# A selective scan with two layer norms: state copies move to GpSimd, the first u to VectorE, and the tail's row arithmetic is rearranged

**Profile.** How to read it: one execution, slowest core, us unless ns; L and a number is a source line. 1 busy time by engine, 2 the same in 40 slices (tenths; PEclk the granted TensorE clock), 3 DMA queues, 4 the chain that set the end, 5 groups by cost and what they waited for, 6 DMA issues and landing times.

```text
span 1209.2 us, 28580 instructions; the slowest of 8 cores (1205.6 to 1209.2 us)
## 1 busy us (share of the span) xinstructions
PE 920.1 (76%) x8919; PEld 595.6 (49%) x9076; DVE 1154.5 (95%) x606; ACT 977.6 (81%) x1719; POOL 944.1 (78%) x686
## 2 busy tenths in 40 slices
PE   4466566756689998767679998767669999688992
PEld 1344444544455555445455555544445555455551
DVE  1999999999999999999999999999999999999966
ACT  1677777777787799999878899998878789999945
POOL 2999788786997677689998777678999667679940
PEclk9588988899899998888899999888899999899996
DMA  8599989977786696545587698545596767458986
GB/s 116 94 138 127 161 132 115 142 122 122 142 147 141 146 168 107 90 101 136 110 175 175 138 162 143 76 107 105 117 177 166 154 128 141 77 127 219 196 181 176
DMA packets 370722, 166.25 MB, mean 137 GB/s; under 512 B 336896, under 2 KB 354656, under 8 KB 369040
## 3 DMA queue, kind: packets, MB, share of 16 engines
q1 hardware_dynamic: 349936, 132.47, 58.5%
q0 software_dynamic: 20640, 31.96, 16.1%
HBM read 83.55 MB, written 25.23 MB: 90 GB/s over the span
## 4 chain that ended last, share of the span: by engine, by line
DVE 27%; issue 21%; ACT 20%; PE 15%; POOL 8%; DMA 6%; SPq 3%; ACTq 1%; DVEq 0%; POOLq 0%
DVE h L1698 27%; ACT dae_x L1300 10%; ACT dae_x L1298 5%; PE pa L970 4%; PE pb L1050 3%; POOL r_b L819 3%; DMA hT<-h 3%; POOL g L718 2%; DMA c_dtw<-dtw 2%; PE pb L949 2%; PE pb L932 1%; SPq L573 1%; POOL r_b L833 1%; PE pa L1150 1%; PE pb L890 1%
## 5 line engine op out<-in xcount | busy, mean ns | idle before, releaser
L1698 DVE TENSOR_TENSOR_SCAN h<-dae_x,pa 128x1024 bf16<-128x1024 f32 x512 | 1116.6, 2262 | 8.7 <-ACT dae_x L1300 4.2
L718 POOL TENSOR_TENSOR g<-h,C_rep 128x1024 bf16<-128x1024 bf16 x294 | 623.4, 2127 | 171.6 <-DVE h L1698 163.2
L970 PE MATMUL pa<-diagB,uT 128*128 128x128 bf16 x4096 | 364.0, 231 | 233.6 <-DVE h L1698 226.8
L1298 ACT ACTIVATE dae_x<-delta,c_A 128x512 f32<-128x512 bf16 x512 | 367.0, 717 | 154.9 <-DVE h L1698 153.5
L970 PEld LDWEIGHTS pa<-diagB,uT 128*128 128x128 bf16 x4096 | 269.0, 102 | 398.4 <-issue 383.8
L1300 ACT ACTIVATE dae_x<-delta,c_A 128x511 f32<-128x511 bf16 x512 | 361.7, 706 | 0.0
L1050 PE MATMUL pb<-r_b,w_sl 128*128 128x512 bf16 x747 | 192.6, 379 | 1.1
L949 PE MATMUL pb<-diagC,hT 128*128 128x128 bf16 x1728 | 148.4, 236 | 4.9 <-DMA hT<-h 4.9
L949 PEld LDWEIGHTS pb<-diagC,hT 128*128 128x128 bf16 x1728 | 123.8, 107 | 26.4 <-issue 15.6
L932 PE MATMUL pb<-g,eye_b 128*128 128x512 bf16 x296 | 122.7, 414 | 7.6 <-issue 3.1
L1050 PEld LDWEIGHTS pb<-r_b,w_sl 128*128 128x128 bf16 x768 | 71.6, 98 | 70.6
(11 more groups left out here) (195 smaller groups left out, 738.7 us busy)
## 6 DMA issues: line engine op xcount, KB each, us to landing
w_sl<-wbf SPq DMA_DIRECT2D x64, 512.0 KB, 4.4
out<-r_b POOLq DMA_DIRECT2D x12, 1024.0 KB, 5.3
wbf<-wsw POOLq DMA_DIRECT2D x64, 128.0 KB, 5.5
x_b<-xT POOLq DMA_DIRECT2D x15, 512.0 KB, 7.7
C_rep<-bcscr SPq DMA_DIRECT2D x20, 256.0 KB, 4.1
hT<-h SPq DMA_TRANSPOSE x216, 3.7
out<-diagB SPq DMA_DIRECT2D x4, 512.0 KB, 5.2
w_sl<-wbf SPq DMA_DIRECT2D x3, 384.0 KB, 3.7
```

The costliest lines, as they stand in the source:

```text
L718: e.tensor_tensor(s.g[:, g % NG, :, :], s.h[:, p, :, :], s.c_rep(p), ALU.mult).then_inc(S["cmul"], 1)
L970: mm = e.matmul(s.ps_b[:, k % 2, n, tb * 128:(tb + 1) * 128], s.uT[:, j % 2, tb, :], s.diagB[:, p, tb, n, :], start=True, stop=True, skip_ ...
L1298: e.activation(s.dae_x[:, k % 3, 0, :], s.delta[:, j % 3, :], AF.Exp, scale=s.c_A[:, n:n + 1])
L1698: e.tensor_tensor_scan(s.h[:, p, :, :].rearrange("p n t -> p (n t)"), s.dae_x[:, k % 3, :, :].rearrange("p n t -> p (n t)"), s.ps_b[:, k % ...
```

**Old kernel.**

| | before |
|---|---|
| median of 3 runs | 1212.08 us |
| profiled execution | 1210.78 us |
| its span, slowest core | 1209.2 us (cores 1205.6 to 1209.2) |
| VectorE busy | 1154.5 us (95%) |
| ScalarE busy | 977.6 us (81%) |
| GpSimd busy | 944.1 us (78%) |
| TensorE busy | 920.1 us (76%) |
| scans, VectorE | 512, busy 1116.6 us, idle before them 8.7 us |
| state copies, ScalarE | 96, busy 19.3 us, mean 201 ns |

**Task.**

```python
# per core: x [L=2048, D=2048], 16 states per channel, rank 128
x_dbl = x @ x_proj_w.T                        # 128 + 16 + 16 columns
delta = softplus(x_dbl[:, :128] @ dt_proj_w.T + dt_proj_b)
B, C = x_dbl[:, 128:144], x_dbl[:, 144:160]
A = -exp(A_log)                               # [D, 16]
# state[t] = exp(delta*A) * state[t-1] + delta*B*x ;  y[t] = sum_n state[t]*C[t]
y = scan(...) + x * D_param
r = layernorm(x + y)
out = (r @ weight) * scale                    # ternary weight, 2048 x 2048
v = max(norm(out), 1e-7); out = out * tanh(v) / (v + 1e-7)
out = out * min(0.99 / max(norm(out), 1e-7), 1)
return layernorm(r + out)
```

**Change tried.** In the head, VectorE copies the B and C rows out of PSUM and makes the first u; the last four x tiles are loaded one by one; the first 128 columns of dtw come in a transfer of their own. Through the kernel, GpSimd makes the copies of the state and the product of A with the first delta of a tile, and ScalarE keeps only the exponential of that product. In the tail, the second variance is computed as vr + 2 cov f + ve2 f^2 in the row factor f, and the first unit of scaling and storing is split in two (9 units).

```diff
@@ gpsimd_program, head
-        e.dma_start(out=s.c_dtw[:], in_=s.dtw_d).then_inc(S["dtw_in"], 16)
-        s.tile_u(e, 0)
+            if q == 2:
+                e.dma_start(out=s.c_dtw[:, 0:128], in_=s.dtw_d[:, 0:128]
+                            ).then_inc(S["dtw0"], 16)
+        e.dma_start(out=s.c_dtw[:, 128:DM], in_=s.dtw_d[:, 128:DM]
+                    ).then_inc(S["dtw_in"], 16)
         for p in range(NH, 5):
             s.diag_b(e, 0, p, S["diag"])
+        e.wait_ge(S["u"], 1)
         s.tile_u(e, 1)
@@ gpsimd_program, step k = 8j + p (after gpsimd_cmul(k - 1))
+            if p == 1 and 1 <= j <= NJ - NDT:
+                s.gpsimd_state(e, j - 1, 1)
+            if p == 5 and j < NJ - NDT:
+                s.gpsimd_state(e, j, 0)
             if p == 4 and j + 2 < NJ:
                 s.tile_u(e, j + 2)
-            if p == 6 and NDT <= j + 2 < NJ:
+            if p == 4 and NDT <= j + 2 < NJ:
+                s.gpsimd_first(e, j + 2)
+            if p == 7 and NDT <= j + 2 < NJ:
                 s.gpsimd_carry(e, j + 2)
@@ gpsimd_x
-        n = 2 if c == 0 and q == 3 else 4
+        n = 1 if c == 0 and q == 3 else 4
...
+            for i, one in enumerate(("xh", "xh2", "xh3")):
+                e.dma_start(out=s.x_b[:, j + 1 + i:j + 2 + i, :],
+                            in_=xin[:, 1 + i:2 + i, :]).then_inc(S[one], 16)
@@ new on GpSimd
+    def gpsimd_state(s, e, j, half):
+        S = s.sem
+        e.wait_ge(S["scan"], j * NP + 4 * half + 4)
+        if j >= NDT:
+            e.wait_ge(S["carry"], j - NDT + 1)
+        q = 4 * half
+        e.tensor_copy(
+            s.state[:, j % NDT, 2 * q:2 * q + 8],
+            s.h[:, q:q + 4, :, TL - 1:TL].rearrange("p q n t -> p (q n t)")
+        ).then_inc(S["st_ev"], 1)
+
+    def gpsimd_first(s, e, j):
+        S = s.sem
+        n = j - NDT
+        e.wait_ge(S["sp_ln"], j + 1)
+        e.wait_ge(S["a_neg"], 1)
+        if n > 0:
+            e.wait_ge(S["a0"], n)
+        e.tensor_tensor(
+            s.ad_f[:], s.c_A[:, j % NDT * NST:(j % NDT + 1) * NST],
+            s.delta[:, j % 3, 0:1].broadcast_to([128, NST]), ALU.mult
+        ).then_inc(S["ad"], 1)
@@ scalar_program
-        s.scalar_bc(e, 0)
-            if p == 3 and NDT <= j + 2 < NJ:
+            if p == 6 and NDT <= j + 2 < NJ:
                 s.scalar_first(e, j + 2)
-            if p == 1 and 1 <= j <= NJ - NDT:
-                s.scalar_state(e, j - 1, 1)
-            if p == 5 and j < NJ - NDT:
-                s.scalar_state(e, j, 0)
@@ scalar_first
-        e.activation(s.d0_f[:], s.delta[:, j % 3, 0:1], AF.Copy
-                     ).then_inc(S["d0"], 1)
-        e.activation(s.a0_f[:], a_tile, AF.Exp, scale=s.d0_f[:, 0:1]
-                     ).then_inc(S["a0"], 1)
+        e.wait_ge(S["ad"], n + 1)
+        e.activation(s.a0_f[:], s.ad_f[:], AF.Exp).then_inc(S["a0"], 1)
@@ vector_program, head
+        e.wait_ge(S["bc_mm"], NDT)
+        e.tensor_scalar(s.bc32, s.ps_bc, 1.0, None, ALU.mult
+                        ).then_inc(S["bc_ev"], 1)
+        e.wait_ge(S["sp_ln"], 1)
+        e.wait_ge(S["xq0"], 16)
+        e.tensor_tensor(s.u_b[:, 0, :], s.delta[:, 0, :], s.x_slot(0),
+                        ALU.mult).then_inc(S["u"], 1)
         for p in range(NH):
             s.diag_b(e, 0, p, S["diag_h"])
@@ last_norm (ve2, cov, vr and mes are made ahead of the factor ff)
-        tt(t("ffe"), mean_e, t("ff"), ALU.mult).then_inc(row, 1)
-        tt(t("ffs"), see, t("ff"), ALU.mult).then_inc(row, 1)
-        stt(t("two"), t("ser"), 2.0, t("ffs"), ALU.mult, ALU.add)
-        tt(t("mm"), t("mean2"), t("mean2"), ALU.mult).then_inc(row, 1)
-        tt(t("v2r"), t("two"), t("ff"), ALU.mult).then_inc(row, 1)
-        tt(t("v2"), t("v2r"), t("sb"), ALU.add).then_inc(row, 1)
-        tt(t("arg"), t("v2"), t("mm"), ALU.subtract).then_inc(row, 1)
+        tt(t("ld"), t("ve2"), t("ff"), ALU.mult).then_inc(row, 1)
+        tt(t("ffe"), t("mes"), t("ff"), ALU.mult).then_inc(row, 1)
+        stt(t("two"), t("cov"), 2.0, t("ld"), ALU.mult, ALU.add)
+        tt(t("lnve"), t("two"), t("ff"), ALU.mult).then_inc(row, 1)
+        tt(t("arg"), t("lnve"), t("vr"), ALU.add).then_inc(row, 1)
```

More of the change, by code:

```diff
@@ L31 @@
     "const_in", "xpw0", "xpw1", "xpw2", "xpw3", "xh", "dtw_in", "wc0", "wc1", "xq0", "xq1", "xq2",
-    "xq3", "bct_in",
+    "xq3", "bct_in", "dtw0", "xh2", "xh3",
     "bc_scr", "ut0", "ut1", "rt_in", "et0", "et1", "w0", "w1",
@@ L37 @@
     "mrow_mm", "ffn_mm",
-    "a_exp", "d1_add", "d0", "a0", "carry", "zero_col", "bc_ev", "du_ev", "sp_exp", "sp_ln", "dae", "st_ev",
+    "a_exp", "d1_add", "a0", "carry", "zero_col", "bc_ev", "du_ev", "sp_exp", "sp_ln", "dae", "st_ev",
     "r_ev", "clo_mm", "mlo_mm", "mhi_ev", "mean_ev", "mrow_ev", "chi_ev", "cw_ev", "e_ev", "srr", "see",
@@ L46 @@
     "cmul_v", "srr_v", "ser",
+    "ad",
 ) + tuple("wr%d" % kt for kt in range(16))
@@ L100 @@
 PER_TB = ("nm0", "nm", "mm", "bq")
-ROWS_LAST = ("m2", "srd", "var", "ve", "epse", "rs2", "sb", "v2r", "v2",
-             "num", "a", "d", "rd", "f1", "ff", "ffe",
-             "ffs", "mean2", "two", "mm", "q1", "q", "arg", "nmr")
+ROWS_LAST = ("m2", "srd", "var", "ve", "epse", "rs2", "sb", "vr", "v2r", "v2",
+             "mes", "me_m", "num", "a", "d", "me2", "rd", "ve2", "f1", "cov",
+             "ff", "vf", "ffe", "two", "mean2", "q", "arg", "nmr")
 AROWS_LAST = ("lv", "v", "w", "rv", "lnq", "rq")
 ST_LAG = 3
+UNITS = ((0, 0, 4), (0, 4, 8)) + tuple(
+    (tb, lo, lo + 8) for tb in range(NTB) for lo in (0, 8))[1:]
 SRR_LAST = (5, 8)
@@ L288, in build @@
             s.bc32 = s.mean_b[0:32, :]
-            s.tok = sb("tok", [128, 46, NTB], F32)
+            s.tok = sb("tok", [128, 48, NTB], F32)
             s.zero_b = sb("zero_b", [128, 2 * NTB], BF16)
-            s.d0_f = sb("d0_f", [128, 1], F32)
+            s.ad_f = sb("ad_f", [128, NST], F32)
             s.a0_f = sb("a0_f", [128, NST], F32)
@@ L466, in sync_program @@
             s.sync_et_last(e, q)
-        for i in range(2 * NTB):
-            tb, half = divmod(i, 2)
+        for i, (tb, lo, hi) in enumerate(UNITS):
             row = LAST * TL + tb * 128
-            col = slice(half * DM // 2, (half + 1) * DM // 2)
+            col = slice(lo * 128, hi * 128)
             e.wait_ge(S["o_ev_l"], i + 1)
@@ L474, in sync_program @@
         e.wait_ge(S["out_p"], LAST * NTB * 16)
-        e.wait_ge(S["out_st"], 2 * NTB * 16)
+        e.wait_ge(S["out_st"], len(UNITS) * 16)
     def sync_tokens(s, e, c, st):
@@ L680, in gpsimd_x @@
         if n < 4:
-            e.dma_start(out=s.x_b[:, j + n:j + 4, :], in_=xin[:, n:4, :]
-                        ).then_inc(S["xh"], 16)
+            for i, one in enumerate(("xh", "xh2", "xh3")):
+                e.dma_start(out=s.x_b[:, j + 1 + i:j + 2 + i, :],
+                            in_=xin[:, 1 + i:2 + i, :]).then_inc(S[one], 16)
     def tile_u(s, e, j):
@@ L848, in tensor_program @@
                 e.wait_ge(S["xq%d" % (dt // 4)], 16)
-            if dt == 14:
-                e.wait_ge(S["xh"], 16)
+            if dt > 12:
+                e.wait_ge(S[("xh", "xh2", "xh3")[dt - 13]], 16)
             s.bc_mm(e, 0, dt)
             s.du_mm(e, 0, dt, s.ps_f(0))
-        e.wait_ge(S["dtw_in"], 16)
+        e.wait_ge(S["dtw0"], 16)
         e.wait_ge(S["du_ev"], 1)
         s.dpre_mm(e, 0, s.ps_f(1))
+        e.wait_ge(S["dtw_in"], 16)
         e.wait_ge(S["bc_ev"], 1)
@@ L1255, in scalar_last @@
         e.wait_ge(S["row_t"], n_last("nmr"))
-        for i in range(2 * NTB):
-            tb, half = divmod(i, 2)
-            out = s.r2_late[tb][:, half * DM // 2:(half + 1) * DM // 2]
+        for i, (tb, lo, hi) in enumerate(UNITS):
+            out = s.r2_late[tb][:, lo * 128:hi * 128]
             e.wait_ge(S["s_ev"], i + 1)
@@ L1279, in scalar_sp_exp @@
             e.wait_ge(S["dae"], (j - 2) * NP)
+        if j >= NDT + 3:
+            e.wait_ge(S["ad"], j - NDT - 2)
         dt = j % NDT
@@ L1307, in scalar_first @@
         n = j - NDT
[L1308 to L1311, removed]
-        e.activation(s.d0_f[:], s.delta[:, j % 3, 0:1], AF.Copy
-                     ).then_inc(S["d0"], 1)
-        e.wait_ge(S["d0"], n + 1)
+        e.wait_ge(S["ad"], n + 1)
         if n > 0:
             e.wait_ge(S["carry"], n)
-        e.activation(s.a0_f[:], a_tile, AF.Exp, scale=s.d0_f[:, 0:1]
-                     ).then_inc(S["a0"], 1)
[L1320 to L1327, removed]
+        e.activation(s.a0_f[:], s.ad_f[:], AF.Exp).then_inc(S["a0"], 1)
     def scalar_r(s, e, j):
@@ L1611, in last_variance @@
                         ).then_inc(row, 1)
+        e.wait_ge(row, n_last("sb"))
+        e.tensor_tensor(t("vr"), t("sb"), t("m2"), ALU.subtract
+                        ).then_inc(row, 1)
     def last_scale(s, e):
@@ L1618, in last_scale @@
         ts, tt = e.tensor_scalar, e.tensor_tensor
-        see = s.ps_st[:, NTB:2 * NTB]
-        e.wait_ge(row, n_last("sb"))
```

(28 more changed lines are left out.)

**Effect.** New time over old: 1.0264, so slower.

The changed kernel takes 1243.92 us (median of 5 runs, 1242.41 to 1245.65) against 1212.08 us before in the same measurement: a ratio of 1.0264, 95% interval 1.0252 to 1.0275. The prediction was 1232 us with a range of 1221 to 1240: the right direction, but 12 us short and 4 us above the top of the range.

A forecast was written before the change was run, and what follows sets the result against it. VectorE's 512 successive scans, 2.18 us apart, set the time, any wait before one paid in full. 1212.1 + 26 - 2.5 - 0.7 - 1 = about 1234, lowered to 1232 us for absorbed backlog; 8 in 10 between 1221 and 1240.

The forecast's parts named there:

- The three chunk borders: At the chunk borders, scans on VectorE wait for state copies that GpSimd makes late: about 6 + 10 + 10, 26 us lost.
- GpSimd's added operations: Three more operations per tile on GpSimd, estimated at 0.22 us each from the carry product.
- the 4.9 and 7.0 us: GpSimd's lateness behind scans 136 and 264, first and second border; added operations bring about 1 and 3 us more.
- The step that failed: Waits for state copies were summed at the three chunk borders only, 26 us; none was counted elsewhere.
- The gains: Small savings set against the 26 us lost: head 2.5, tail 0.7, ScalarE 1 us.
- 2.5 us for the head: Head: u on VectorE and an earlier first slice of dtw bring the first scan forward, gaining 2.5 us.
- 0.7 for the tail: Tail: a few row operations fewer and storing that starts sooner, gaining 0.7 us.
- 1 for a relieved ScalarE: Through the kernel: ScalarE with less work may spare scans 1 us of waits.
- 2 more in rounding down: Sum of about 1234 lowered to 1232, as gaps opening when scans slip may partly absorb GpSimd's backlog.
- the forecast 2.3: Head: the first scan starts earlier, from 36.3 to about 34 us, 2.3 us sooner.
- The opposite case: Scans do not wait, copies fall into GpSimd's gaps, only head and tail count: 1208 us; chance of faster 0.05.

**Why the direction was right and the size 12 us short.**

**The main cause.** The change is slower because 96 copies of the scans' last state columns, 0.2 us each, were moved from ScalarE to GpSimd, where each stands in program order behind work that is late. A scan on VectorE, the engine that sets the time, then waits for the copy: 31.0 us in 14 waits in the profile of the changed kernel, out of a measured loss of 31.8 us. The copies alone, moved in the otherwise unchanged kernel, took it from 1212.55 to 1243.11 us. That it is their place in the order and not their work shows in the changed kernel with the same copies on the same engine, one step earlier: 1229.58 us, with 7.6 us of such waits instead of 31.0. That the busy shares said nothing is seen as well: GpSimd was busy for 78% of the span, and a scan needed its copy just where GpSimd was behind.

**The three chunk borders: right.** The prediction took GpSimd's times at the borders from the trace before, set them against the starts of the scans that would need a copy, and expected 6 + 10 + 10 = 26 us. Measured were 6.6, 8.6 and 9.2, in all 24.4. The estimate of GpSimd's added operations at 0.22 us each held too (copy 0.19 in the median, product 0.22). How far they would push the backlog held less well: to the 4.9 and 7.0 us read from the trace the prediction added 1 and 3 us, and the measured sums are 1.7 and 1.6 above them.

**The step that failed: only the borders were searched.** The prediction put the wait for a copy at nothing everywhere else. But GpSimd is behind at the start as well, since it builds six blocks of diagB and one of diagC (operands of TensorE's products) before its first product of h and C. At scan 8, the first that waits for a copy, VectorE stood still for 6.66 us. The rows that would have told were there, in the kernel before: VectorE's first scans, and GpSimd's product for the scan p = 4 of the first tile.

```profile
36.30 24.07 DVE L1698 TENSOR_TENSOR_SCAN h<-dae_x,pa 128x1024 bf16<-128x1024 f32 x11 [2.89 <-PE pa L970]
58.70 4.21 POOL L718 TENSOR_TENSOR g<-h,C_rep 128x1024 bf16<-128x1024 bf16 x2
```

The first of the two products started at 58.70 us, and a copy behind it could be made at 60.8; the eighth scan, at a pitch of 2.18 us, was done at about 36.3 + 8 x 2.18 = 53.7. That is 7 us, by the same reckoning as at the borders, and the run with the copies alone moved waited 7.3 there. This one term is more than half of the miss; with it the prediction would have been 1238.7 us, inside its range.

**The gains: not found in the whole.** The prediction took off 2.5 us for the head, 0.7 for the tail, 1 for a relieved ScalarE, and 2 more in rounding down for gaps that might absorb the backlog. With the head alone changed the kernel took 1210.86 against 1212.49 us, a gain of 1.6 (interval 0.5 to 2.7). Its first scan began only 0.6 us earlier on average over the cores, not the forecast 2.3. The reason is that the first scan stands in VectorE's program behind two blocks of diagB, and these now overlap with three that GpSimd builds. VectorE's and then GpSimd's head in the changed kernel:

```profile
29.29 0.42 DVE L1554 TENSOR_TENSOR u_b<-delta,x_b 128x512 bf16<-128x512 bf16 x1 [2.42 <-ACT delta L1323]
29.63 5.76 DVE L767 TENSOR_TENSOR diagB<-eye_b,bcT 128x1024 bf16<-128x1024 bf16 x2
35.31 8.80 DVE L1729 TENSOR_TENSOR_SCAN h<-dae_x,pa 128x1024 bf16<-128x1024 f32 x4
```

```profile
29.54 7.61 POOL L767 TENSOR_TENSOR diagB<-eye_b,bcT 128x1024 bf16<-128x1024 bf16 x3 [20.27 <-DMA bcT<-mean_b]
```

VectorE's two blocks took 3.32 us before (1.22 and 2.17, the second begun while GpSimd made its u) and 5.76 here, GpSimd's three 6.59 before and 7.61 here. The u was indeed quick, 0.42 us against 1.89 on GpSimd, and its result lay ready while VectorE was still building. The Trainium skill, "SBUF — State Buffer", Who interferes with whom, says that a VectorE instruction with two SBUF inputs contends with a GpSimd instruction that reads SBUF; both diag builds are of that kind, and the trace agrees with 2.92 us a block for VectorE where the two run side by side. The scans, of which one input is in PSUM, stayed at 2262 ns.

With the tail alone changed the kernel took 1212.15 against 1212.55 us, no difference. From the end of the last scan to the end of the span the slowest core of the full change needed 53.5 us against 50.5 before, but that compares two different cores: over the eight it was 52.6 on average (51.6 to 53.5) against 51.9 (50.5 to 53.6).

**ScalarE's relief: one of its two moves costs by itself.** The prediction counted 1 us for a ScalarE with less work. The first product of a tile, A times delta, moved to GpSimd alone (with the exponential and the carry product placed as in the change), cost 12.2 us (1224.67 against 1212.49), since ScalarE's exponential then waits for GpSimd, 23.6 us in 6 waits, and holds up the work behind it: scans waited 10.2 us for decays instead of 4.2, and 7.8 for TensorE instead of 3.3. In the full change this hardly shows: ScalarE waited 5.3 us for the product, and scans waited 0.6 to 1.2 us for decays, depending on the core, against 1.8 to 4.2 before. So the forecast 1 us may well be there, beside 31 us of waits for copies. The likely reason that the first product costs so little there is that the waits for the copies stop VectorE, and with it ScalarE, at the same borders, while GpSimd catches up; no run isolates this. The two costs overlap instead of adding: 12.2 and 30.6 us alone, 31.8 together with head and tail.

**The sum.** Predicted 1212.1 + 26 - 2.5 - 0.7 - 1 - 2 = 1232; measured 1212.1 + 24.4 (borders) + 6.7 (scan 8) + 0.7 (what is left for all the rest) = 1243.9 us. So 6.7 us of the miss are the wait at scan 8, and most of the remainder is the 6.2 us that had been taken off. On average over the eight profiled cores the first scan began at 35.7 us against 35.8 before, the idle time between scans rose from 3.8 to 35.5 us, the scans' busy time by 1.4, and the time after the last scan by 0.7. The opposite case that the prediction named, copies falling into gaps of GpSimd, did not happen.

**What to carry to other kernels.**

Before a small operation is moved from one in-order engine to another, take its slack from the trace at every place where its consumer needs it: when the new engine comes to that point of its program against when the bound engine asks, at the start of the kernel and at stage borders above all. Mean busy shares hide a backlog that comes and goes, and a 0.2 us operation behind it can cost its consumer 7 us. Where two moves lean on the same backlog, undoing one uncovers the other, so each should be timed alone before the sum is split.

**What the runs showed of the hardware that was not expected.**

Building diagB on VectorE and GpSimd at once cost both: 2.92 us a block on VectorE, against 1.22 for the one of the kernel before that was begun while GpSimd was idle; and up to 2.88 us on GpSimd, against 1.87 in a stretch of three with VectorE in its scans (5.61 / 3). GpSimd's u was slowed as well: 1.89 us beside VectorE's blocks in the kernel before, 1.15 for the next one. The scans and GpSimd's products did not disturb each other so: in the kernel before no scan took less than 2259 or more than 2287 ns, and no product less than 2112 or more than 2147, though GpSimd was idle beside some of the scans and busy beside most.
